# A gated cross-attention layer with a routed expert layer on one core: the choice of the next expert's rows, the scaling of results and the split of weights are laid out anew over engines and chunks

## The chip, the cores and the metric

One core of one Trainium2 chip runs the whole program in one launch. The metric is the device time of that launch in microseconds (us): the median of the runs, and for the profile the time of the one execution that the profiler recorded.

## The reference

Activations x are [32, 256, 256] (8192 tokens of width 256). First a cross-attention with 16 heads, then an expert layer, each behind a tanh gate:

```python
x = x + tanh(g_xattn) * attention(layernorm(x), ctx, ctx, Wq, bq, ..., Wo, bo)
xf = layernorm(x).reshape(8192, 256)
probs = softmax(xf @ router_w.T)                 # 8 experts
topw, topi = top_k(probs, 2)                     # weights normed to sum 1
# each expert keeps its 1280 (= 1.25 * 8192 / 8) rows of highest weight
g = disp @ wg;  u = disp @ wu                    # [1280,256] x [256,1024] per expert
eo = (silu(g) * u) @ wd                          # [1280,1024] x [1024,256]
out[row] += weight * eo                          # scatter-add of the kept rows
x = x + tanh(g_ffn) * out
```

## The kernel before, in words

`attention` computes everything up to the router weights and is not touched. `experts` does the rest with five instruction streams, each written out by hand in the order in which its engine runs it; semaphores tie them together.

The 8 experts have 1280 rows each, in 5 chunks of 256 rows, so 40 chunks. A chunk is number nn, or (e, q): expert e, q = 0 to 4. Its work:

- GpSimd (`gather`) fetches the rows of chunk nn+2 by two indirect DMAs. TensorE (`slots_to_columns`) transposes them into ps_z. ScalarE (`tokens_high`) and VectorE (`tokens_low`) split them into a half-precision high part zh and low part zl.
- TensorE `up` is done for m = 0 to 3, 24 matmuls each into ps_g and ps_u, from zh, zl and the split weights wh, wl. After each, ScalarE makes sg = silu(ps_g), VectorE hs = ps_u * sg, ScalarE hh = half(hs) (`hidden_high`, one m later, and for m = 3 at once), VectorE hl = hs - hh (`hidden_low`, likewise).
- TensorE `down`, 48 matmuls into ps_y, comes one chunk late. TensorE's order in chunk nn is: up 0, up 1, transposes of nn+1, down of nn-1, up 2, up 3.
- `weigh` scales ps_y of chunk nn-1 by the slot weights wsc (`slot_weights`) into y: on VectorE, at m = 2 of chunk nn, two instructions (L1641). GpSimd `scatter` then adds the two halves of y to the output by indirect DMAs (L1236); the second waits until the first has landed. GpSimd's order in a chunk is: gather nn+2, scatter nn-1.
- The next expert's weights come in three pieces of 1 MB. ScalarE's `split_high` (wh, L1404) runs at m = 2 of q = 0, 1, 2; VectorE's `split_low` (wl, L1632) at m = 3 of q = 0, 1, 2.

Between these lies the choice of the next expert's rows (`select` on VectorE, `help_select` on TensorE), cut into turns n = 0 to 17. Turns 0 to 10 narrow a threshold (mask, cnt on VectorE; a small matmul into ps_i sums over partitions), turns 11 and 12 compute ranks and places, turn 12 also hits and rhs (`slot_rhs`, 128x1280 in half precision, both on VectorE); turns 13 to 16 build one `hot` each, and TensorE multiplies hot by rhs in a group of 16 small matmuls (`slot_sums`, L1288); turn 17 turns the sums into the indices gidx and sidx (`slot_indices`). Turns 0 to 3 of an expert are done in chunk q = 4 of the expert two before, turns 4 + 4q + x at place x = 0 to 3 of chunk q of the expert before. The places on TensorE are: x = 0 between the halves of down, x = 1 after down, x = 2 after up 2, x = 3 after up 0 of the next chunk. On VectorE: x = 0 in m = 0, x = 1 and x = 2 in m = 1 (before and after zl), x = 3 in m = 2.

`all_pairs` runs the 4 pairs of experts: the first and the last written out, pairs 1 and 2 as a loop of two turns on every engine, so one jump back per engine, after expert 3:

```python
pair(0)
with eng.Fori(1, E // 2 - 1) as j:
    pair(j)
pair(E // 2 - 1)
```

Of the kernel before, what the change touches and what calls it, by code (L numbers as in the profile page):

```python
# [1000 lines left out]
PICKS = RADIX - 1  # L1001
LEAD = 4
TURNS = 4


def weight_pieces(n):
# [9 lines left out]
def experts(nc, dram, wsel, wts, ident, raw):  # L1016

    out_rows, rows = dram["out_rows"], dram["rows_flat"]
    with ExitStack() as es:
# [53 lines left out]
        got = [sb(f"got{n}", [P, CH, ROW]) for n in range(2)]  # L1073
        zh = [sb(f"zh{n}", [P, KC, CS], F16) for n in range(2)]
        zl = [sb(f"zl{n}", [P, KC, CS], F16) for n in range(2)]
        wsc = [sb(f"wsc{n}", [P, CH, 1]) for n in range(2)]
        sg = [sb(f"sg{n}", [P, 2, CS]) for n in range(2)]
        hs = [sb(f"hs{n}", [P, 2, CS]) for n in range(2)]
        hh = [sb(f"hh{n}", [P, FC, CS], F16) for n in range(2)]
# [61 lines left out]

        def all_pairs(eng, pair):

            pair(0)
            with eng.Fori(1, E // 2 - 1) as j:
                pair(j)
            pair(E // 2 - 1)

        def later(e):

# [34 lines left out]
        @block.gpsimd  # L1185
        def _(pool):
            fl = dict(allow_small_or_imprecise_dtypes=True)
            sel = nc.gpsimd.affine_select
            nc.gpsimd.iota(steps[:], [[1, PICKS]], base=1, channel_multiplier=0).then_inc(cp, 1)
            nc.gpsimd.memset(ones[:], 1.0).then_inc(cp, 1)  # L1190
            nc.gpsimd.memset(zero[:], 0.0).then_inc(cp, 1)
            nc.gpsimd.memset(tri[:], 1.0).then_inc(cp, 1)
            nc.gpsimd.memset(tmask[:], 1.0).then_inc(cp, 1)
            pool.wait_ge(cp, 5)
            sel(out=tri[:], in_=tri[:], compare_op=ALU.is_ge, fill=0.0, base=-1,
                pattern=[[1, P]], channel_multiplier=-1).then_inc(cp, 1)
# [26 lines left out]

            def scatter(nn, par, ep, q):


                pool.wait_ge(y_done, nn + 1)
                alone(pool)
                if q == 0 and ep == 0 and not due(nn):
                    pool.wait_ge(zero_out, 16)  # L1230
                for c in range(CH):
                    t = q * CH + c
                    if due(nn * 2 + c):
                        pool.wait_ge(added, 32 * nn + 16 * c)
                        alone(pool)
                    nc.gpsimd.indirect_dma_start(  # L1236
                        out=out_rows, out_offset=bass.IndirectOffsetOnAxis(ap=sidx[ep][:, t:t + 1], axis=0),
                        in_=y[par][:, c, :], in_offset=None, compute_op=ALU.add).then_inc(added, 16)

            pool.wait_ge(wts_in, 16)  # L1240
            gather(0, 0, 0, 0, 0)
            gather(1, 1, 0, 0, 1)

            def pair(j):
                for k in range(2 * CHUNKS):
                    ep, q = k // CHUNKS, k % CHUNKS
# [12 lines left out]

        @block.tensor  # L1260
        def _(pe):
# [30 lines left out]
            def help_select(e, n):  # L1292
# [4 lines left out]
                    totals(e)  # L1297
                elif n == ROUNDS + 1:
                    ranks(e)
                elif ROUNDS + 3 <= n < ROUNDS + 3 + OHG:  # L1300
                    slot_sums(e, n - ROUNDS - 3)

            for k in range(ROUNDS):
                sums(0, k)
# [89 lines left out]
        def _(act):  # L1394
# [3 lines left out]
            def split_high(e, ep, n):  # L1398
# [3 lines left out]
                if n == 0 and due(e - 1):  # L1402
                    act.wait_ge(y_mm, CHUNKS * (e - 1))
                nc.scalar.activation(wh[ep][:, weight_pieces(n)], raw[:, weight_pieces(n)], ACT.Copy,  # L1404
                                     scale=W_SCALE).then_inc(wh_done, 1)

            def tokens_high(nn, par):

                act.wait_ge(z_mm, nn + 1)
# [16 lines left out]
            def pair(j):  # L1426
                for k in range(2 * CHUNKS):
                    ep, q, par = k // CHUNKS, k % CHUNKS, k % 2
                    nn, e = j * (2 * CHUNKS) + k, j * 2 + ep
                    for m in range(PAIRS):  # L1430
# [5 lines left out]
                                             scale=1.0 / (Z_SCALE * W_SCALE)).then_inc(sg_done, 1)  # L1436
                        if m:
                            hidden_high(nn, par, m - 1)
                        if m == PAIRS - 1:
                            hidden_high(nn, par, m)  # L1440
                        if m == 1 and (q < CHUNKS - 1 or later(e)):
# [2 lines left out]
                            split_high(e + 1, 1 - ep, q)  # L1444

            all_pairs(act, pair)

        @block.vector
        def _(dve):
# [68 lines left out]
                nc.vector.scalar_tensor_tensor(out=pe_x[:], in0=tile_i[:], scalar=-float(LO), in1=pos_i[:], op0=ALU.mult,  # L1518
                                               op1=ALU.add).then_inc(place, 1)

            def slot_rhs(e):

                dve.wait_ge(place, 7 * e + 6)
                nc.vector.tensor_tensor(hits[:], je_x[:].unsqueeze(2).to_broadcast([P, T, HI]),  # L1524
                                        slot_j[:].unsqueeze(1).to_broadcast([P, T, HI]), ALU.is_equal).then_inc(hits_done, 1)
                dve.wait_ge(hits_done, e + 1)
                if due(e):
                    dve.wait_ge(hot_used, OHG * e)
                nc.vector.tensor_tensor(rhs[:], hits[:], tok_v[:].unsqueeze(2).to_broadcast([P, T, HI]),
                                        ALU.mult).then_inc(rhs_done, 1)  # L1530

            def hot_group(e, g):

                if g == 0:
# [29 lines left out]
            def select(e, ep, n):  # L1564
# [11 lines left out]
                    tiles_before(e)  # L1576
                elif n == ROUNDS + 2:
                    places(e)
                    slot_rhs(e)
                elif n < ROUNDS + 3 + OHG:  # L1580
                    hot_group(e, n - ROUNDS - 3)
                elif n == ROUNDS + 3 + OHG:
                    slot_indices(e, ep)

            def low_quarter(k):
# [10 lines left out]

            dve.wait_ge(cp, C_STEPS)
            nc.vector.tensor_scalar(first[:], steps[:], BITS * (ROUNDS - 1), None, ALU.logical_shift_left).then_inc(cand_set, 1)
            for n in range(ROUNDS + 4 + OHG):
                if n == ROUNDS + 1:  # L1600
                    dve.wait_ge(cp, CONSTS)
                select(0, 0, n)
# [14 lines left out]

            def slot_weights(nn, par, e):

                if due(nn - 1):  # L1620
                    dve.wait_ge(y_done, nn - 1)
                nc.vector.tensor_scalar(wsc[par][:], got[par][:, :, bass.ds(e + D, 1)], g_out[:, 0:1], None,
                                        ALU.mult).then_inc(wsc_done, 1)

            tokens_low(0, 0)
# [2 lines left out]
            def split_low(e, ep, n):  # L1628
# [6 lines left out]
            def weigh(nn, par):  # L1635

                dve.wait_ge(y_mm, nn + 1)
                if due(nn - 1):
                    dve.wait_ge(added, 32 * (nn - 1))
                for c in range(CH):  # L1640
                    last = nc.vector.tensor_scalar(y[par][:, c, :], ps_y[par][:, c * D:(c + 1) * D], wsc[par][:, c, :],  # L1641
                                                   None, ALU.mult)
                last.then_inc(y_done, 1)

            def hidden_low(nn, par, m):

# [4 lines left out]
            def pair(j):  # L1651
                for k in range(2 * CHUNKS):
# [9 lines left out]
                    for m in range(PAIRS):  # L1662
# [20 lines left out]
                        if m == 2 and due(nn):  # L1683
                            weigh(nn - 1, 1 - par)
                        if m == 2 and (q < CHUNKS - 1 or later(e)):
                            slot_weights(nn + 1, 1 - par, e if q < CHUNKS - 1 else e + 1)
                        if m == 3 and q < PREP and later(e):
                            split_low(e + 1, 1 - ep, q)
                        if m == PAIRS - 1:
                            hidden_low(nn, par, m)  # L1690

            all_pairs(dve, pair)
            weigh(E * CHUNKS - 1, 1)


def block_program(nc, x, ctx_t, g_xattn, g_ffn, wq, bq, wk, bk, wv, bv, wo, bo, router, wg, wu, wd, out):
# [53 lines left out]
```

## Time and profile before

| | us |
|---|---|
| median of 3 runs (1437.59 to 1441.93) | 1441.63 |
| the profiled execution, device time | 1446.32 |
| its span, first to last instruction | 1444.6 |
| TensorE busy (share of the span) | 1291.9 (89%) |
| VectorE busy | 1020.8 (71%) |
| ScalarE busy | 709.1 (49%) |
| GpSimd busy | 479.8 (33%) |

The span is what the trace covers; the device time is 1.7 us more. Busy time of TensorE counts overlapping matmuls once and their ends are modelled, so small gaps between matmuls are read from their start times.

### The profile page before, as it was taken

How to read it: one execution, taken by the hardware profiler on the slowest of the kernel's cores; microseconds unless marked ns; L12 is line 12 of the kernel's file. 1: busy time of each engine (PE TensorE's matmuls, PEld its weight loads, DVE VectorE, ACT ScalarE, POOL GpSimd, SP SyncE). 2: the span in 40 equal slices, each digit the busy share in tenths (PEclk: the TensorE clock that was granted, in tenths of full speed). 3: DMA queues.
4: the chain of work that ended last, by engine and by line, in shares of the span. 5: the costliest groups of instructions: out<-in, count | busy, mean ns of one | idle time of the engine just before them, and what ended most of it. 6: DMA issues, size and time to landing. Idle time of an engine off the chain costs nothing.

```text
span 1444.6 us, 34790 instructions
## 1 busy us (share of the span) xinstructions
PE 1291.9 (89%) x12560; PEld 971.4 (67%) x12560; DVE 1020.8 (71%) x1898; ACT 709.1 (49%) x1162; POOL 479.8 (33%) x575
## 2 busy tenths in 40 slices
PE   3899999999999999973179999999989999999995
PEld 2455555556666655542168888888878888888884
DVE  1787877777777777726878787877857788685441
ACT  2477777777777777752033233433323333333331
POOL 5133344444444344322012332333333333332222
PEclk9899999999999999985579999999999999999998
DMA  3245545444454545334123232232322323221112
GB/s 109 75 106 133 137 123 138 140 141 141 140 140 137 139 139 134 105 128 103 62 85 81 34 93 60 60 89 33 94 59 56 89 34 92 58 40 33 31 24 22
DMA packets 156370, 131.33 MB, mean 91 GB/s; under 512 B 32736, under 2 KB 143200, under 8 KB 156256
## 3 DMA queue, kind: packets, MB, share of 16 engines
q1 hardware_dynamic: 139744, 107.67, 26.4%
q0 software_dynamic: 15360, 21.31, 9.0%
q8 instruction: 76, 1.25, 0.4%
q10 hardware_dynamic: 1152, 0.79, 0.2%
q14 instruction: 38, 0.31, 0.1%
HBM read 71.38 MB, written 28.70 MB: 69 GB/s over the span
## 4 chain that ended last, share of the span: by engine, by line
PE 39%; DVE 9%; issue 3%; ACT 1%; DMA 0%; POOL 0%; DVEq 0%; ACTq 0%; POOLq 0%
PE ps_y L1348 12%; PE ps_g L1334 12%; PE ps_u L1334 12%; DVE hl L1648 1%; DVE hs L1668 1%; PE ps_i L1288 1%; DVE mask L1466 1%; ACT sg L1435 1%; DVE hits L1524 1%; DVE hot L1539 1%; PE ps_z L1318 1%; DVE cnt L1471 1%; DVE wl L1591 1%; DVE y L1641 0%; ACT wh L1404 0%
## 5 line engine op out<-in xcount | busy, mean ns | idle before, releaser
L918 DVE TENSOR_REDUCE mx<-ps_s 128x4 f32<-128x1024 f32 x256 | 312.3, 1220 | 113.8 <-PE ps_s L554 113.6
L1435 ACT ACTIVATE sg<-ps_g 128x512 f32<-128x512 f32 x160 | 95.3, 596 | 425.2 <-PE ps_u L1334 425.2
L748 ACT ACTIVATE pT<-ps_k 128x1024 f32<-128x1024 f32 x256 | 260.3, 1017 | 79.2 <-PE ps_k L569 78.8
L1236 POOL DMA_INDIRECT out_rows<-y,sidx x80 | 135.6, 1695 | 428.1 <-issue 157.3
L1668 DVE SCALAR_TENSOR_TENSOR hs<-ps_u,sg 128x512 f32<-128x512 f32 x160 | 110.2, 689 | 157.1 <-ACT sg L1435 156.5
L1348 PE MATMUL ps_y<-wh,hh 128*128 128x256 f16 x640 | 175.3, 274 | 6.5 <-DVE hl L1648 6.5
L1334 PE MATMUL ps_g<-zh,wh 128*128 128x256 f16 x640 | 176.4, 276 | 3.7 <-issue 2.4
L1334 PE MATMUL ps_g<-zh,wl 128*128 128x256 f16 x640 | 176.2, 275 | 2.3 <-issue 2.3
L1334 PE MATMUL ps_u<-zh,wh 128*128 128x256 f16 x640 | 176.2, 275 | 0.0
L1334 PE MATMUL ps_g<-zl,wh 128*128 128x256 f16 x640 | 176.1, 275 | 0.0
L1334 PE MATMUL ps_u<-zl,wh 128*128 128x256 f16 x640 | 176.1, 275 | 0.0
L1334 PE MATMUL ps_u<-zh,wl 128*128 128x256 f16 x640 | 176.1, 275 | 0.0
L1348 PE MATMUL ps_y<-wh,hl 128*128 128x256 f16 x640 | 175.2, 274 | 0.0
L1348 PE MATMUL ps_y<-wl,hh 128*128 128x256 f16 x640 | 175.2, 274 | 0.0
L583 PE MATMUL ps_v<-pT,va 128*32 128x256 f32 x2048 | 139.2, 390 | 1.1 <-ACT pT L748 1.1
L1220 POOL DMA_INDIRECT got<-rows,gidx x80 | 84.7, 1059 | 107.4 <-DVE sidx L1561 58.5
L1424 ACT CAST hh<-hs 128x512 f16<-128x512 f32 x160 | 98.1, 613 | 33.6 <-DVE hs L1668 33.6
L554 PE MATMUL ps_s<-ka,qa 48*128 48x256 f16 x1024 | 99.9, 273 | 15.2 <-DVE mx L918 6.7
L569 PE MATMUL ps_k<-qa,ka 49*128 49x256 f16 x1024 | 101.7, 277 | 12.7 <-ACT pT L748 9.8
L1648 DVE TENSOR_TENSOR hl<-hs,hh 128x512 f16<-128x512 f32 x160 | 109.3, 683 | 1.6
L503 POOL TENSOR_TENSOR ve<-mv,eps_sb 128x2 f32<-128x2 f32 x32 | 6.3, 196 | 274.5 <-DVE mv L975 274.5
L569 PEld LDWEIGHTS ps_k<-qa,ka 49*128 49x128 f16 x1024 | 29.4, 94 | 90.5 <-issue 46.4
(177 smaller groups left out, 2628.9 us busy)
## 6 DMA issues: line engine op xcount, KB each, us to landing
xt<-in_x SPq DMA_DIRECT2D x32, 256.0 KB, 4.1
cT<-in_ctx SPq DMA_DIRECT2D x32, 256.0 KB, 2.9
qa<-qh SPq DMA_DIRECT2D x128, 64.0 KB
ka<-kh SPq DMA_DIRECT2D x128, 64.0 KB, 2.6
xr<-in_x SPq DMA_DIRECT2D x32, 256.0 KB, 2.7
rb<-rinv SPq DMA_DIRECT2D x32, 256.0 KB
out_rows<-x SPq DMA_DIRECT2D x32, 256.0 KB, 2.3
rows<-zr SPq DMA_DIRECT2D x32, 256.0 KB, 2.5
```

What stands on the lines that cost most here:

```text
L554: last = nc.tensor.matmul(ps_s[:, a * 512 + c * S:a * 512 + (c + 1) * S], qa[rB][lo:lo + KROWS, t, c * P:(c + 1) * P], ka[rB][lo:lo + KROW ...
L569: last = nc.tensor.matmul(ps_k[:, a * 512 + c * S:a * 512 + (c + 1) * S], ka[rC][lo:lo + KROWS + 1, t, c * P:(c + 1) * P], qa[rC][lo:lo + ...
L583: last = nc.tensor.matmul(ps_v[g // 2][32 * j:32 * j + 32, (g % 2) * S:(g % 2 + 1) * S], va[:, rr, g % 2, c, value_slot(s), :], pT[:, (s / ...
L748: nc.scalar.activation(pT[:, t % NPT, :, :, :].rearrange("p a c q -> p (a c q)"), ps_k[:], ACT.Exp, scale=SM_SCALE / M_SCALE).then_inc(p_d ...
L918: nc.vector.tensor_reduce(mx[:, t // 4, :, :, t % 4].rearrange("p c a -> p a c"), ps_s[:].rearrange("p (a c k) -> p a c k", a=KC, c=TC), A ...
L1236: nc.gpsimd.indirect_dma_start(out=out_rows, out_offset=bass.IndirectOffsetOnAxis(ap=sidx[ep][:, t:t + 1], axis=0), in_=y[par][:, c, :], i ...
L1334: last = nc.tensor.matmul(bank[:, h * CS:(h + 1) * CS], w[:, a:a + P], zz[:, c, :], start=(k == 0), stop=(k == len(terms) - 1))
L1348: last = nc.tensor.matmul(ps_y[par][:, c * D:(c + 1) * D], hx[:, f, c * P:(c + 1) * P], w[:, a:a + D], start=(k == 0), stop=(k == len(term ...
L1424: nc.scalar.copy(hh[par][:, 2 * m:2 * m + 2, :], hs[m % 2][:]).then_inc(hh_done, 1)
L1435: nc.scalar.activation(sg[m % 2][:], ps_g[m % 2][:].rearrange("p (c q) -> p c q", c=2), ACT.Silu, scale=1.0 / (Z_SCALE * W_SCALE)).then_in ...
L1648: nc.vector.tensor_tensor(hl[par][:, 2 * m:2 * m + 2, :], hs[m % 2][:], hh[par][:, 2 * m:2 * m + 2, :], ALU.subtract).then_inc(hl_done, 1)
L1668: nc.vector.scalar_tensor_tensor(out=hs[m % 2][:], in0=ps_u[m % 2][:].rearrange("p (c q) -> p c q", c=2), scalar=H_SCALE / (Z_SCALE * W_SC ...
```

## The change

- The loop over pairs becomes straight code on every engine.
- `weigh` moves to ScalarE, at m = 3 of the chunk between hh of m = 2 and hh of m = 3, with the scale taken from wsc; wsc gets three buffers, and `slot_weights` waits for an older y.
- rhs = hits * tok_v moves from VectorE to GpSimd (`slot_values`), in chunk q = 2 after that chunk's gather and ahead of its scatter; `slot_hits` on VectorE keeps the other half.
- The four groups of `slot_sums` and `slot_indices` come one turn later (14 to 17, and 18).
- `split_low` runs at (q, m) = (1, 3), (3, 1), (3, 3) instead of (0, 3), (1, 3), (2, 3).

```diff
+LOW_AT = ((1, 3), (3, 1), (3, 3))
...
-            pair(0)
-            with eng.Fori(1, E // 2 - 1) as j:
+            for j in range(E // 2):
                 pair(j)
-            pair(E // 2 - 1)
...
+            def slot_values(e):
+
+                pool.wait_ge(hits_done, e + 1)
+                if due(e):
+                    pool.wait_ge(hot_used, OHG * e)
+                nc.gpsimd.tensor_tensor(rhs[:], hits[:], tok_v[:].unsqueeze(2).to_broadcast([P, T, HI]),
+                                        ALU.mult).then_inc(rhs_done, 1)
...
+                    if q == 2 and later(e):
+                        slot_values(e + 1)
                     if due(nn):
                         q1 = (q - 1) % CHUNKS
                         scatter(nn - 1, (k - 1) % 2, ep if q else 1 - ep, q1)
...
-                elif ROUNDS + 3 <= n < ROUNDS + 3 + OHG:
-                    slot_sums(e, n - ROUNDS - 3)
+                elif ROUNDS + 4 <= n < ROUNDS + 4 + OHG:
+                    slot_sums(e, n - ROUNDS - 4)
...
+            def weigh(nn, par):
+
+                act.wait_ge(y_mm, nn + 1)
+                act.wait_ge(wsc_done, nn + 1)
+                if due(nn - 1):
+                    act.wait_ge(added, 32 * (nn - 1))
+                for c in range(CH):
+                    last = nc.scalar.activation(y[par][:, c, :], ps_y[par][:, c * D:(c + 1) * D], ACT.Copy,
+                                                scale=wsc[nn % 3][:, c, :])
+                last.then_inc(y_done, 1)
...
+                        if m == 3 and due(nn):
+                            weigh(nn - 1, 1 - par)
                         if m == PAIRS - 1:
                             hidden_high(nn, par, m)
...
-                if due(nn - 1):
-                    dve.wait_ge(y_done, nn - 1)
-                nc.vector.tensor_scalar(wsc[par][:], got[par][:, :, bass.ds(e + D, 1)], g_out[:, 0:1], None,
+                if due(nn - 2):
+                    dve.wait_ge(y_done, nn - 2)
+                nc.vector.tensor_scalar(wsc[nn % 3][:], got[par][:, :, bass.ds(e + D, 1)], g_out[:, 0:1], None,
...
-                        if m == 3 and q < PREP and later(e):
-                            split_low(e + 1, 1 - ep, q)
+                        if (q, m) in LOW_AT and later(e):
+                            split_low(e + 1, 1 - ep, LOW_AT.index((q, m)))
```

On GpSimd, from the scatter of chunk (0, 0) to that of chunk (0, 1), before:

```order
225 L1236 DMA out_rows<-y,sidx 8320x256 [waits y_done,zero_out]
226 L1236 DMA out_rows<-y,sidx 8320x256 [waits added]
227 L1220 DMA got<-rows,gidx 128x264 [waits z_mm,wsc_done]
228 L1220 DMA got<-rows,gidx 128x264
229 L1236 DMA out_rows<-y,sidx 8320x256 [waits y_done,added]
230 L1236 DMA out_rows<-y,sidx 8320x256 [waits added]
```

and now, with the multiplication between them:

```order
226 L1235 DMA out_rows<-y,sidx 8320x256 [waits y_done,zero_out]
227 L1235 DMA out_rows<-y,sidx 8320x256 [waits added]
228 L1219 DMA got<-rows,gidx 128x264 [waits z_mm,wsc_done]
229 L1219 DMA got<-rows,gidx 128x264
230 L1244 TENSOR_TENSOR rhs<-hits,tok_v 128x1280 [waits hot_used,hits_done]
231 L1235 DMA out_rows<-y,sidx 8320x256 [waits y_done,added]
232 L1235 DMA out_rows<-y,sidx 8320x256 [waits added]
```

The first two rows are the scatter of chunk (0, 0), issued in chunk (0, 1); rhs for expert 1 stands behind it and behind the two gathers of chunk (0, 4).

On VectorE, m = 2 and 3 of chunk (0, 1) and then hits in chunk (0, 2), before (the first wl is piece 1 of expert 1):

```order
586 L1641 TENSOR_SCALAR y<-ps_y,wsc 128x256 [waits y_mm]
587 L1641 TENSOR_SCALAR y<-ps_y,wsc 128x256
588 L1622 TENSOR_SCALAR wsc<-got,g_out 128x2 [waits y_done]
589 L1668 SCALAR_TENSOR_TENSOR hs<-ps_u,sg 128x512 [waits hl_done,sg_done]
590 L1648 TENSOR_TENSOR hl<-hs,hh 128x512 [waits hh_done]
591 L1632 SCALAR_TENSOR_TENSOR wl<-raw,wh 128x2048 [waits wh_done]
592 L1648 TENSOR_TENSOR hl<-hs,hh 128x512 [waits hh_done]
...
601 L1524 TENSOR_TENSOR hits<-je_x,slot_j 128x1280 [waits place]
602 L1529 TENSOR_TENSOR rhs<-hits,tok_v 128x1280 [waits hot_used,hits_done]
603 L1668 SCALAR_TENSOR_TENSOR hs<-ps_u,sg 128x512 [waits hl_done,sg_done]
```

and now (wl is piece 0):

```order
583 L1643 TENSOR_SCALAR wsc<-got,g_out 128x2
584 L1679 SCALAR_TENSOR_TENSOR hs<-ps_u,sg 128x512 [waits hl_done,sg_done]
585 L1659 TENSOR_TENSOR hl<-hs,hh 128x512 [waits hh_done]
586 L1653 SCALAR_TENSOR_TENSOR wl<-raw,wh 128x2048 [waits wh_done]
587 L1659 TENSOR_TENSOR hl<-hs,hh 128x512 [waits hh_done]
...
596 L1551 TENSOR_TENSOR hits<-je_x,slot_j 128x1280 [waits rhs_done,place]
597 L1679 SCALAR_TENSOR_TENSOR hs<-ps_u,sg 128x512 [waits hl_done,sg_done]
```

y is gone from the stream, wl of piece 0 stands where wl of piece 1 stood, and hits is followed at once by hs.

On ScalarE, one chunk's m = 2 and m = 3 now (chunk (3, 2)):

```order
665 L1457 ACTIVATE sg<-ps_g 128x512 [waits hs_done,gu_mm]
666 L1446 CAST hh<-hs 128x512 [waits hs_done]
667 L1415 ACTIVATE wh<-raw 128x2048 [waits raw_in_2]
668 L1457 ACTIVATE sg<-ps_g 128x512 [waits hs_done,gu_mm]
669 L1446 CAST hh<-hs 128x512 [waits hs_done]
670 L1425 ACTIVATE y<-ps_y,wsc 128x256 [waits added,wsc_done,y_mm]
671 L1425 ACTIVATE y<-ps_y,wsc 128x256
672 L1446 CAST hh<-hs 128x512 [waits hs_done]
```

y stands behind hh of m = 2, and hh of m = 3 behind y.

## Rows read from the trace of the kernel before

**Rows 1.** Busy time 729 to 1432 us: PE, PEld, DVE, ACT, POOL (x count), PEclk, DMA, GB/s.

```profile
729.00:1432.00 703.00, 680.25 (x6458) 600.76 (x6456) 497.73 (x1006) 236.68 (x380) 213.09 (x154) 0.99 0.27 59
```

**Rows 2.** The chain that ended last, halves of down in four chunks: start, us, what.

```profile
1064.57 2.62 PE ps_y L1348 x24
1088.70 2.62 PE ps_y L1348 x24
...
1158.55 2.62 PE ps_y L1348 x24
1174.81 2.62 PE ps_y L1348 x24
```

**Rows 3.** TensorE in order of time, at the loop's jump: start, took, what, [idle before].

```profile
1077.55 0.28 PE L1334 MATMUL ps_g<-zh,wh 128*128 128x256 f16 x1 [2.43 <-issue]
...
1080.59 0.37 PE L1334 MATMUL ps_g<-zh,wl 128*128 128x256 f16 x1 [2.32 <-issue]
```

**Rows 4.** The waits from 740 us on: who waited for whom, total, times, longest.

```profile
DVE base L1546 <- PE ps_i L1288: 12.2, 7, 1.7
PE ps_i L1288 <- DVE hot L1539: 7.5, 7, 1.2
PE ps_y L1348 <- DVE hl L1648: 6.5, 7, 2.8
```

**Rows 5.** TensorE in order of time, chunk (5, 2): the first group of small matmuls.

```profile
1214.83 0.67 PE L1288 MATMUL ps_i<-rhs,hot 128*64 128x20 f16 x16 [1.18 <-DVE hot L1539]
```

**Rows 6.** ScalarE in order of time, chunk (5, 1), m = 3: hh of m = 2.

```profile
1203.27 0.61 ACT L1424 CAST hh<-hs 128x512 f16<-128x512 f32 x1
```

**Rows 7.** VectorE in order of time, chunk (5, 1), m = 2, to chunk (5, 2), m = 0.

```profile
1202.09 0.86 DVE L1641 TENSOR_SCALAR y<-ps_y,wsc 128x256 f32<-128x256 f32 x2
1204.62 2.28 DVE L1632 SCALAR_TENSOR_TENSOR wl<-raw,wh 128x2048 f16<-128x2048 f32 x1
...
1209.42 1.49 DVE L1524 TENSOR_TENSOR hits<-je_x,slot_j 128x1280 f16<-128x1280 f16 x1
1210.94 1.49 DVE L1529 TENSOR_TENSOR rhs<-hits,tok_v 128x1280 f16<-128x1280 f16 x1
```

**Rows 8.** GpSimd in order of time, over the same chunks.

```profile
1203.97 1.61 POOL L1236 DMA_INDIRECT out_rows<-y,sidx  x1 [6.44 <-issue]
1208.57 1.58 POOL L1236 DMA_INDIRECT out_rows<-y,sidx  x1 [2.98 <-PE ps_z L1318]
1210.45 1.35 POOL L1220 DMA_INDIRECT got<-rows,gidx  x1 [0.30 <-issue]
1212.11 1.17 POOL L1220 DMA_INDIRECT got<-rows,gidx  x1 [0.30 <-issue]
```

**Rows 9.** Two GpSimd instructions that began while VectorE ran wl or hl, in order of time.

```profile
751.59 1.90 POOL L1220 DMA_INDIRECT got<-rows,gidx  x1 [0.30 <-issue]
...
750.38 2.29 DVE L1632 SCALAR_TENSOR_TENSOR wl<-raw,wh 128x2048 f16<-128x2048 f32 x1
...
1188.27 2.06 POOL L1236 DMA_INDIRECT out_rows<-y,sidx  x1 [6.72 <-issue]
...
1188.16 0.68 DVE L1648 TENSOR_TENSOR hl<-hs,hh 128x512 f16<-128x512 f32 x1
```

**Rows 10.** Groups by line: xcount, busy us, mean ns of one, idle before.

```profile
L729 ACT ACTIVATE q<-ps_p,bq_sb 128x256 f32<-128x256 f32 x64 | 26.9, 470 | 48.3 <-PE ps_p L671 48.3
...
L1220 POOL DMA_INDIRECT got<-rows,gidx x80 | 84.7, 1059 | 107.4 <-DVE sidx L1561 58.5 <-issue 25.5 <-DVE wsc L1622 23.4
L498 POOL TENSOR_TENSOR xb<-xr,bo_g 128x512 f32<-128x512 f32 x32 | 52.1, 1627 | 0.0
L465 POOL TENSOR_TENSOR ql<-q,qh 128x512 f16<-128x512 f32 x32 | 37.1, 1159 | 79.0 <-DVE qh L925 79.0
```

**Rows 11.** TensorE at the last down: in the chain that ended last, and in order of time.

```profile
1424.30 7.07 PE ps_y L1348 x48
...
1424.30 0.39 PE L1348 MATMUL ps_y<-wh,hh 128*128 128x256 f16 x1 [2.79 <-DVE hl L1648]
```

More of the change, by code:

```diff
@@ L1075, in experts @@
         zl = [sb(f"zl{n}", [P, KC, CS], F16) for n in range(2)]
-        wsc = [sb(f"wsc{n}", [P, CH, 1]) for n in range(2)]
+        wsc = [sb(f"wsc{n}", [P, CH, 1]) for n in range(3)]
         sg = [sb(f"sg{n}", [P, 2, CS]) for n in range(2)]
@@ L1238, in scatter @@
                         in_=y[par][:, c, :], in_offset=None, compute_op=ALU.add).then_inc(added, 16)
+            def slot_values(e):
[4 more added lines that the diff above has]
+                                        ALU.mult).then_inc(rhs_done, 1)
+            pool.wait_ge(cp, CONSTS)
+            slot_values(0)
             pool.wait_ge(wts_in, 16)
@@ L1446, in _ @@
             all_pairs(act, pair)
+            weigh(E * CHUNKS - 1, 1)
         @block.vector
@@ L1519, in places, with slot_hits @@
                                                op1=ALU.add).then_inc(place, 1)
-            def slot_rhs(e):
+            def slot_hits(e):
                 dve.wait_ge(place, 7 * e + 6)
+                if due(e):
+                    dve.wait_ge(rhs_done, e)
                 nc.vector.tensor_tensor(hits[:], je_x[:].unsqueeze(2).to_broadcast([P, T, HI]),
                                         slot_j[:].unsqueeze(1).to_broadcast([P, T, HI]), ALU.is_equal).then_inc(hits_done, 1)
[L1526 to L1530, printed above, removed]
             def hot_group(e, g):
@@ L1578, in select @@
                     places(e)
-                    slot_rhs(e)
+                    slot_hits(e)
                 elif n < ROUNDS + 3 + OHG:
                     hot_group(e, n - ROUNDS - 3)
-                elif n == ROUNDS + 3 + OHG:
+                elif n == ROUNDS + 4 + OHG:
                     slot_indices(e, ep)
@@ L1598, in _ @@
             nc.vector.tensor_scalar(first[:], steps[:], BITS * (ROUNDS - 1), None, ALU.logical_shift_left).then_inc(cand_set, 1)
-            for n in range(ROUNDS + 4 + OHG):
+            for n in range(ROUNDS + 5 + OHG):
                 if n == ROUNDS + 1:
@@ L1633, in split_low @@
                                                op0=ALU.mult, op1=ALU.subtract).then_inc(wl_done, 1)
[L1635 to L1643, printed above, removed]
             def hidden_low(nn, par, m):
@@ L1682, in pair @@
                             select_now(2)
-                        if m == 2 and due(nn):
-                            weigh(nn - 1, 1 - par)
                         if m == 2 and (q < CHUNKS - 1 or later(e)):
                             slot_weights(nn + 1, 1 - par, e if q < CHUNKS - 1 else e + 1)
-                        if m == 3 and q < PREP and later(e):
-                            split_low(e + 1, 1 - ep, q)
+                        if (q, m) in LOW_AT and later(e):
+                            split_low(e + 1, 1 - ep, LOW_AT.index((q, m)))
                         if m == PAIRS - 1:
@@ L1692, in _ @@
             all_pairs(dve, pair)
-            weigh(E * CHUNKS - 1, 1)
 def block_program(nc, x, ctx_t, g_xattn, g_ffn, wq, bq, wk, bk, wv, bv, wo, bo, router, wg, wu, wd, out):
```

## The prediction

> **What bounds the kernel now.** I began with the windows by stretch. From 729 us to 1432 us the 40 chunks of the experts run: TensorE is busy 680 of 703 us at a granted clock of 0.99, VectorE 498, ScalarE 237, GpSimd 213 [rows 1]. Nothing of the change lies before 680 us. In this stretch only what makes TensorE wait costs time, and work taken off the other engines is worth only the waits that it ends. A half of down is 24 matmuls in 2.62 us [rows 2], 0.109 us each at the full clock (2.4 GHz), and that pace holds wherever there is no wait. So I looked for the places where it breaks.
>
> There are four kinds.
>
> - **The jump of the loop.** In the chain that ended last, down of one chunk follows that of the chunk before by 16.26 us (1158.55 to 1174.81), but by 24.13 us where the loop jumps (1064.57 to 1088.70) [rows 2]: 7.9 us more. In order of time two waits for nothing but issue stand there, 2.43 and 2.32 us [rows 3]; the remaining 3 us are matmuls at half clock behind them.
> - **hl, before down.** TensorE waits for hl seven times, 6.5 us [rows 4]. The longest, 2.8 us, is the last down of the program [rows 11]; the other six are chunks with q = 1, 3.7 us, where hl of m = 3 stood behind wl of piece 0 in the fullest chunk of VectorE.
> - **hot, before the first group of small matmuls**, in q = 2: seven times, 7.5 us, none over 1.2 [rows 4].
> - **The tail**, where 2.79 us of idle time are followed by a down of 7.07 us in place of 2 x 2.62 = 5.24 [rows 11, 2]: the clock had fallen to its lower level (1.2 GHz), worth 1.8 us.
>
> **The change, part by part.**
>
> *Straight code.* It takes the jump away: -7.9 us. Pairs 0 and 3 are straight code already and show no such wait, so I count nothing for the longer program.
>
> *y to ScalarE, wl moved.* Chunk q = 0 loses y (0.86 us) and wl (2.28 us) [rows 7] from VectorE, more than the waits of 3.7 / 6 = 0.6 us there: -3.7 us. wl in q = 1, m = 3 is as before, where down did not wait. ScalarE is busy a third of the time; two y cost there what the nearest row shows, 0.47 us each from PSUM in the same shape [rows 10], and chunk by chunk this hides behind up. In the last chunk nothing covers it: y stands between hh of m = 2 and hh of m = 3, and hl, down and all that follows wait for it, at most 0.9 us; hh waited a little there anyway, so +0.7.
>
> *Groups one turn later.* hot of turn 13 is made where it was, while its group has moved from the end of down to the end of up 2, 2.6 us later, and the longest wait was 1.2. The seven waits end: -7.5 us.
>
> *rhs on GpSimd.* What is late next is rhs. Up to now VectorE made it right after hits in 1.49 us [rows 7], early enough. On GpSimd it stands behind a chain, which I follow for chunks (5, 1) and (5, 2).
>
> 1. hh of m = 2 ends at 1203.27 + 0.61 = 1203.9 [rows 6]; two y of 0.47 end at 1204.8. Before, y ended at 1202.09 + 0.86 = 1202.95 [rows 7].
> 2. The scatter began 1.0 us after y, at 1203.97 [rows 8]; so it begins at 1205.8. But now VectorE is in the middle of wl, 1204.62 to 1206.90 [rows 7], with 1.1 us to go. A gather that began at 751.59 with 1.08 us of wl left took 1.90 us, against a mean of 1.06 [rows 9, 10]; a scatter that began at 1188.27 with 0.57 us of hl left took 2.06 us, against 1.61 for the one at 1203.97, under which no such instruction ran at the start [rows 8, 9]. Both were held about as long as VectorE's instruction lasted. I add 1.0: 1205.8 + 1.6 + 1.0 = 1208.4.
> 3. The second scatter waits for the first to land, 3.0 us, then 1.6 us: 1213.0. Two gathers and their gaps took 3.1 us behind it (1210.15 to 1213.28) [rows 8]: 1216.1.
> 4. rhs itself. No row has it on GpSimd. Its nearest are two-input instructions of 512 elements at 1.16 us with a half-precision output (L465) and 1.63 us (L498) [rows 10]; for 1280 elements that is 2.9 and 4.1 us. The floor is VectorE's own 1.49. I take 2.9, as L465 is the nearer in its types: 1219.0.
> 5. TensorE wants it when up 2 is over. Down ended at 1214.83 - 1.18 = 1213.65 [rows 5], up 2 takes 2.6: 1216.3.
>
> TensorE then waits 2.7 us in every expert but the last: 7 x 2.7 = +18.9 us. By the bounds the wait is between 0.3 us (rhs in 1.49, the scatter not held) and 3.9 us (4.1).
>
> *The clock behind that wait.* An idle time of 2.79 us was followed by the lower clock and cost 1.8 us [rows 11]; the seven of up to 1.2 us by none, since the stretch has 0.99 [rows 1, 4]. 2.7 us is nearest to the first. I take five falls of seven, 5 x 1.8 = +9.0 us, with 0 and 12.6 as bounds.
>
> *The start.* Before the first chunk the choice for expert 0 runs alone, and rhs is on its path once. GpSimd's 2.9 us begin where VectorE's 1.49 did, but VectorE goes on with hot beside them. +0.4 us, between 0 and 2.9 - 1.49 = 1.4.
>
> **Sum:** -7.9 - 3.7 - 7.5 + 18.9 + 9.0 + 0.7 + 0.4 = +9.9 us, 1446.3 to 1456.2 for the profiled execution. That execution is 4.7 us above the median; the same difference on the median gives 1451.5 us.
>
> **A rule weighed.** For step 2 the rows say that a scatter is held while VectorE reads two inputs from SBUF. The Trainium skill, in "SBUF — State Buffer", section "Who interferes with whom", says that such an instruction holds only the shared read interface, against a GpSimd instruction that reads SBUF, and infers that writing descriptors needs the write interface and so is not held. By that rule step 2 loses its 1.0 us, which is the second rival below: 1435.5 us by the rule, 1451.5 by the rows. The trace of before does not agree: the gather held 0.84 us beside wl and the scatter held 0.45 beside hl both write descriptors.
>
> **The rivals.**
>
> - *The wait is there, the clock stays up.* +18.9 without the 9.0: +0.9 us, 1442.5. For it: TensorE's wait follows and precedes dense work, unlike the tail. Against: the tail's idle time was as long. 15%.
> - *The scatter is not held.* The chain ends 1.0 us sooner, TensorE waits 1.7 us, 11.9 in all, and with no fall of the clock the sum is -6.1 us, 1435.5; this is the side faster than before. With two falls it is -2.5, 1439. All else being -19.1 + 0.7 + 0.4 = -18.0, it decides from a wait of 2.0 us down: -18.0 + 7 x 2.0 = -4.0. Against it stand the holds of [rows 9]. 22%, of which 17 faster by over 0.3%.
> - *rhs comes in time.* The scatter is not held and rhs takes nearly what VectorE took: TensorE waits 7 x 0.3 us, and the sum is -15.9, 1426 (1425.7). Against: every two-input row of GpSimd is slower per element than VectorE's. 13%.
> - *Something else is slower still.* slot_indices now waits for a group behind down (it waited 12.2 us in seven times before [rows 4], some 4 us each now), with two wl of 2.28 us behind it before the next down, and five hs and hl of 0.7 us each [rows 9]. Between that group and that down TensorE has four ups, 10.5 us; VectorE has 8.1 us and slot_indices. If it runs over by 1 us seven times, or straight code stalls as the jump did, the sum is about +17, 1459. 8%.
>
> **The numbers.** Forecast 42%, rivals 15, 22, 13 and 8. About 0.3% (4.3 us) is what a measurement of this kernel can tell from no change. Slower: 42 + 8 = 50%. Within: 15 + 5 = 20%. Faster: 17 + 13 = 30%. The likeliest case alone runs from 1447 (a wait of 2.3 us, four falls: -18.0 + 16.1 + 7.2) to 1463 (3.9 us, seven falls: -18.0 + 27.3 + 12.6). The range over all cases is 1430 to 1460: it leaves out the third rival and the upper end of the first case.
>
> **What would show it.** In the profile after: no wait for issue near 1078 us; no wait of TensorE for hot in q = 2 and none for hl but the last; instead "ps_i waits for POOL rhs" seven times with 2.7 us each; the scatter of q = 0 chunks taking 2.6 us beside wl, rhs 2.9 us; half clock behind most of these waits. The prediction is wrong if those seven waits are below 2 us (scatter or rhs shorter than I said), if the clock stays at its upper level through them, or if TensorE waits for hl in q = 4.

## The result, and the profile after the change

| | before | after |
|---|---|---|
| median of 4 runs each, us | 1441.78 (1437.59 to 1442.68) | 1471.92 (1465.67 to 1473.68) |
| ratio | 1 | 1.0207, 95% interval 1.0170 to 1.0244 |
| profiled execution, us | 1446.3 | 1470.75 |
| its span, us | 1444.6 | 1469.0 |
| its mean granted clock | 0.953 | 0.944 |
| start of the first up, us | 728.76 | 728.87 |

Slower by 2.1%, 30.1 us, where +9.9 was forecast; outside the range. Everything happens in the stage of the experts, whose first matmul starts 0.1 us later than before. The windows by stage (columns as in [rows 1]), first the stage, then four pieces of one chunk of it:

```profile
729.00:1456.00 727.00, 689.65 (x6458) 607.49 (x6457) 465.56 (x919) 262.79 (x460) 249.85 (x161) 0.97 0.26 57
...
872.00:878.00 6.00, 4.26 (x32) 3.29 (x33) 1.36 (x2) 0.00 (x0) 1.69 (x1) 0.50 0.09 25
878.60:886.00 7.40, 7.40 (x80) 6.55 (x78) 3.89 (x6) 3.66 (x8) 1.78 (x1) 1.00 0.17 18
...
861.00:862.00 1.00, 1.00 (x11) 0.90 (x10) 0.97 (x4) 0.86 (x2) 0.00 (x0) 1.00 0.85 344
862.00:863.00 1.00, 1.00 (x11) 0.89 (x10) 1.00 (x2) 0.00 (x0) 0.00 (x0) 1.00 1.01 410
863.00:864.00 1.00, 1.00 (x12) 0.89 (x10) 1.00 (x2) 0.00 (x0) 0.00 (x0) 1.00 1.09 321
```

The stage is 24 us longer than [rows 1] with the same 6458 matmuls. VectorE gave off 32 us of work and ScalarE and GpSimd took 26 and 37, and none of that shows in the time by itself. What does is 37 us in which TensorE is idle (727 - 690; 23 before) and a granted clock of 0.97 for 0.99. The waits from 740 us on:

```profile
POOL out_rows L1235 <- DMA out_rows<-y,sidx: 150.6, 39, 6.1
...
DVE base L1567 <- PE ps_i L1299: 31.3, 7, 4.5
PE ps_i L1299 <- POOL rhs L1244: 30.0, 7, 5.2
...
PE ps_y L1359 <- DVE hl L1659: 3.2, 1, 3.2
```

Against [rows 4]: hot and six of the seven hl are gone, and so is the jump of [rows 3]. In their place stands rhs, seven times, 30.0 us: 5.24, 5.23, 3.78, 3.66, 5.23, 3.79 and 3.03. The chain behind one of them, chunks (1, 1) and (1, 2), in order of time on ScalarE, VectorE, SyncE, GpSimd, VectorE again and TensorE:

```profile
856.03 0.85 ACT L1425 ACTIVATE y<-ps_y,wsc 128x256 f32<-128x256 f32 x2
...
856.87 2.29 DVE L1653 SCALAR_TENSOR_TENSOR wl<-raw,wh 128x2048 f16<-128x2048 f32 x1
...
859.25 0.37 SPq L1013 DMA_DIRECT2D raw<-in_L_ffn_wg  x1
...
857.82 2.83 POOL L1235 DMA_INDIRECT out_rows<-y,sidx  x1 [7.14 <-ACT y L1425]
865.86 2.55 POOL L1235 DMA_INDIRECT out_rows<-y,sidx  x1 [5.21 <-DMA out_rows<-y,sidx]
868.71 1.01 POOL L1219 DMA_INDIRECT got<-rows,gidx  x1 [0.30 <-issue]
870.02 1.29 POOL L1219 DMA_INDIRECT got<-rows,gidx  x1 [0.30 <-issue]
871.34 2.35 POOL L1244 TENSOR_TENSOR rhs<-hits,tok_v 128x1280 f16<-128x1280 f16 x1
...
865.75 1.22 DVE L1560 TENSOR_TENSOR hot<-slot_p,pe_x 128x1024 f16<-128x1024 f16 x1
...
873.74 0.66 PE L1299 MATMUL ps_i<-rhs,hot 128*64 128x20 f16 x9 [5.23 <-POOL rhs L1244]
```

Read it downwards; the last row ends with its view, and the group goes on to 16 matmuls, here and below. y ends at 856.88 and the scatter begins 0.94 us later, beside wl: 2.83 us for [rows 8]'s 1.61. At 859.25, when wl is done, SyncE issues the next load of 1 MB, while the scatter is still being written. From 861 to 864 us the DMA engines are full, at up to 410 GB/s (windows above), and the scatter lands 5.21 us after its end. The second scatter began 0.11 us behind a hot and took 2.55 for [rows 8]'s 1.58. rhs ends at 873.69, TensorE has idled 5.23 us, and the clock stands at 0.50 just behind it and at 1.00 from 878.6 on.

The same five instructions in the last such chunk, where no load follows wl since the last expert's weights are all in:

```profile
1311.46 2.83 POOL L1235 DMA_INDIRECT out_rows<-y,sidx  x1 [7.18 <-ACT y L1425]
1317.43 1.75 POOL L1235 DMA_INDIRECT out_rows<-y,sidx  x1 [3.14 <-DMA out_rows<-y,sidx]
1319.49 2.00 POOL L1219 DMA_INDIRECT got<-rows,gidx  x1 [0.31 <-issue]
1321.79 0.97 POOL L1219 DMA_INDIRECT got<-rows,gidx  x1 [0.30 <-issue]
1322.79 2.35 POOL L1244 TENSOR_TENSOR rhs<-hits,tok_v 128x1280 f16<-128x1280 f16 x1
...
1325.19 0.36 PE L1299 MATMUL ps_i<-rhs,hot 128*64 128x20 f16 x6 [3.03 <-POOL rhs L1244]
```

The landing takes 3.14 us and TensorE waits 3.03. In the other six the landing took 6.06, 5.21, 5.07, 4.94, 5.43 and 5.06.

Such a load is no novelty: before, SyncE issued one of the same size in the same place. But the scatter was earlier. Before the change, SyncE near chunk (5, 1), and the windows of 1 us there:

```profile
1207.00 0.38 SPq L1012 DMA_DIRECT2D raw<-in_L_ffn_wu  x1
...
1206.00:1207.00 1.00, 1.00 (x12) 0.90 (x10) 1.00 (x2) 0.00 (x0) 0.00 (x0) 1.00 0.95 105
1207.00:1208.00 1.00, 1.00 (x11) 0.92 (x10) 1.00 (x2) 0.00 (x0) 0.00 (x0) 1.00 0.18 26
1208.00:1209.00 1.00, 1.00 (x11) 0.92 (x10) 0.81 (x6) 1.00 (x2) 0.43 (x1) 1.00 0.67 127
1209.00:1210.00 1.00, 1.00 (x12) 0.90 (x10) 0.97 (x4) 0.60 (x2) 1.00 (x1) 1.00 0.90 373
```

The scatter ended at 1205.58, its data went at 105 GB/s before 1207, and the load's followed from 1208 on. There the load is issued 1.4 us behind the scatter's end (1.4 to 1.6 in the six experts that have such a load); after the change 1.4 us ahead of it (859.25 against 860.65).

### The profile page after: what moved, and what is told of

Read it like the earlier page. It is cut to its first block, busy times and chain, and to the rows that moved or that the text cites. A ratio compares the mean times of both kernels' runs of the same rounds, so it can differ in the third digit from the quotient of the medians.

```text
span 1469.0 us, 34179 instructions
## 1 busy us (share of the span) xinstructions
PE 1300.4 (89%) x12560; PEld 978.5 (67%) x12560; DVE 992.4 (68%) x1810; ACT 734.6 (50%) x1242; POOL 519.9 (35%) x583
## 4 chain that ended last, share of the span: by engine, by line
PE 38%; DMA 5%; POOL 3%; issue 2%; ACT 2%; DVE 1%; POOLq 0%; DVEq 0%
PE ps_g L1345 12%; PE ps_u L1345 12%; PE ps_y L1359 11%; DMA out_rows<-y,sidx 4%; PE ps_i L1299 1%; POOL got L1219 1%; POOL rhs L1244 1%; PE ps_z L1329 1%; ACT wh L1415 1%; POOL out_rows L1235 1%; ACT hh L1446 1%; ACT y L1425 0%; DMA got<-rows,gidx 0%; ACT sg L1457 0%; DVE mask L1491 0%
## 5 line engine op out<-in xcount | busy, mean ns | idle before, releaser
L1235 POOL DMA_INDIRECT out_rows<-y,sidx x80 | 150.9, 1886 | 402.8 <-ACT y L1425 229.1
L1345 PE MATMUL ps_g<-zh,wh 128*128 128x256 f16 x640 | 179.8, 281 | 1.3 <-DVE zl L1635 1.3
L1345 PE MATMUL ps_g<-zl,wh 128*128 128x256 f16 x640 | 179.8, 281 | 0.0
L1345 PE MATMUL ps_g<-zh,wl 128*128 128x256 f16 x640 | 179.8, 281 | 0.0
L1659 DVE TENSOR_TENSOR hl<-hs,hh 128x512 f16<-128x512 f32 x160 | 117.8, 736 | 7.6 <-ACT hh L1446 7.0
L1219 POOL DMA_INDIRECT got<-rows,gidx x80 | 89.8, 1122 | 91.1 <-DVE sidx L1582 40.0
```

Source lines behind the costliest of these rows:

```text
L1219: nc.gpsimd.indirect_dma_start(out=got[par][:, c, :], out_offset=None, in_=rows, in_offset=bass.IndirectOffsetOnAxis(ap=gidx[ep][:, t:t + ...
L1235: nc.gpsimd.indirect_dma_start(out=out_rows, out_offset=bass.IndirectOffsetOnAxis(ap=sidx[ep][:, t:t + 1], axis=0), in_=y[par][:, c, :], i ...
L1345: last = nc.tensor.matmul(bank[:, h * CS:(h + 1) * CS], w[:, a:a + P], zz[:, c, :], start=(k == 0), stop=(k == len(terms) - 1))
L1659: nc.vector.tensor_tensor(hl[par][:, 2 * m:2 * m + 2, :], hs[m % 2][:], hh[par][:, 2 * m:2 * m + 2, :], ALU.subtract).then_inc(hl_done, 1)
```

## The experiments

The theory after the result: TensorE waits for rhs because y is late; a late y meets wl (scatter held) and the load (landing slow); and each wait costs the clock besides. Rival causes were GpSimd's rhs being slow in itself, and the straight code or the later groups costing something. All edits are made to the kernel after the change unless it is said otherwise. Ratios are to the kernel before, run on the same chip (1438.67 us there for the first four, 1440.13 for the other four).

**rhs back on VectorE**, right behind hits, for expert 0 as well; all else stays.

```diff
-            pool.wait_ge(cp, CONSTS)
-            slot_values(0)
...
-                    if q == 2 and later(e):
-                        slot_values(e + 1)
...
+                dve.wait_ge(hits_done, e + 1)
+                if due(e):
+                    dve.wait_ge(hot_used, OHG * e)
+                nc.vector.tensor_tensor(rhs[:], hits[:], tok_v[:].unsqueeze(2).to_broadcast([P, T, HI]),
+                                        ALU.mult).then_inc(rhs_done, 1)
```

> The changed kernel with the multiplication rhs = hits * tok_v back on VectorE, right behind hits; all else as changed. If the whole loss is the wait of TensorE for GpSimd's rhs (30.0 us in seven waits, and the half clock behind each), the seven waits are gone, the clock stays up from 740 us to the last down, and the time is that of before less the jump (7.9), the waits for hl (3.7) and for hot (7.5), plus about 1 at the end: 1442 - 18 = 1424 us, between 1420 and 1428. If straight code, or slot_indices behind down, cost something of their own, it stays above 1432.

Measured 1420.93 us, 0.9878 (0.9859 to 0.9898). TensorE's waits from 740 us on, all of them:

```profile
PE ps_y L1355 <- DVE hl L1661: 3.2, 1, 3.2
PE ps_z L1325 <- DMA got<-rows,gidx: 0.2, 1, 0.2
```

Moving this one instruction per expert back takes the whole loss away, and what is left of the change is a gain of 17.7 us. The scatters are as late as in the change (held 2.83 us, landings 5.1 to 6.0 in six experts) and TensorE waits for none of it, as nothing on its path stands behind them.

**The load held back** until rhs of that expert is done.

```diff
+                            if n == 0 and due(e):
+                                sp.wait_ge(rhs_done, e + 1)
+                                alone(sp)
                             load_weights(sp, dram, raw, e + 1, n, raw_in[n])
```

> The changed kernel, but the load of the next expert's first weight piece (1 MB) waits until rhs is done; wl stays at (1, 3). If that load is what makes the first scatter of q = 0 land in 5.0 to 6.1 us in place of 3.0 in six of seven experts, the landing goes back to 3.0 to 3.2 in all, each wait of TensorE for rhs falls by 2 to 3 us to about 2.0 to 2.4 us, as in the last expert but one of the changed kernel (3.03, where no load follows) or less, and the time falls by 7 x 2 = 14 us to about 1456, to 1446 if the clock also stays up. If the landing is slow for another reason (y written later by ScalarE, the held scatter itself), nothing changes: 1472.

Measured 1455.46 us, 1.0122 (1.0102 to 1.0141). GpSimd in order of time, chunks (1, 1) and (1, 2), and TensorE's waits:

```profile
850.15 2.83 POOL L1238 DMA_INDIRECT out_rows<-y,sidx  x1 [7.16 <-ACT y L1428]
855.94 1.93 POOL L1238 DMA_INDIRECT out_rows<-y,sidx  x1 [2.96 <-DMA out_rows<-y,sidx]
...
PE ps_i L1302 <- POOL rhs L1247: 21.3, 7, 3.1
```

The landings took 2.96 to 3.26 us in all seven, so the load is what stretched them; the waits are 3.03 to 3.06 in all seven, more than the 2.0 to 2.4 expected. The hold of 2.83 stays.

**wl of piece 0 back in q = 0**, so that none runs, and no load is issued, beside that scatter.

```diff
-LOW_AT = ((1, 3), (3, 1), (3, 3))
+LOW_AT = ((0, 3), (3, 1), (3, 3))
```

> The changed kernel with LOW_AT = ((0, 3), (3, 1), (3, 3)): wl of piece 0 back in q = 0, so neither wl nor a weight load lies on the scatter in q = 1. If VectorE's wl holds that scatter (2.83 us) and the load behind it slows the landing, the scatter takes 1.6 to 1.8 us and lands in 3.0, and TensorE's wait for rhs falls from 4.3 us to 4.3 - 1.2 - 2.1 = 1.0 us or so: 7 x 3.3 = 23 us and most of the clock's falls with it (7 x 1.8 = 12), 1472 - 23 - 12 = 1437, between 1432 and 1446. If the chain is long by ScalarE's late y and rhs itself alone, the wait stays above 3 us and the time above 1465.

Measured 1439.32 us, 0.9996 (0.9980 to 1.0011). The same two views:

```profile
854.33 1.78 POOL L1235 DMA_INDIRECT out_rows<-y,sidx  x1 [3.66 <-ACT y L1425]
859.19 2.47 POOL L1235 DMA_INDIRECT out_rows<-y,sidx  x1 [3.08 <-DMA out_rows<-y,sidx]
...
PE ps_i L1299 <- POOL rhs L1244: 13.4, 7, 3.4
```

The scatter takes 1.78 and the wait 1.66 in six experts (3.43 in the first), not 1.0: the second scatter now meets a hot each time and takes 2.4 to 2.6 us. That is the second rival's wait of 1.7 us made real; with three falls of the clock it comes out at no change.

**The kernel before with its loop written out**, nothing else.

```diff
-            pair(0)
-            with eng.Fori(1, E // 2 - 1) as j:
+            for j in range(E // 2):
                 pair(j)
-            pair(E // 2 - 1)
```

> The kernel before with the loop over pairs written out and nothing else. If the jump costs what the trace shows, two waits for issue and the slow clock behind them are gone: 1442 - 8 = 1434 us, 1432 to 1436, and nothing else moves. If straight code pays for instruction supply elsewhere, it stays at 1442.

Measured 1432.17 us, 0.9951 (0.9934 to 0.9969), -6.5 us. The waits for issue are gone; those for hot (7.1 us in 7) and hl (5.7 in 7) are close to [rows 4].

**y back on VectorE** at m = 2, rhs left on GpSimd.

```diff
-                        if m == 3 and due(nn):
-                            weigh(nn - 1, 1 - par)
...
+                        if m == 2 and due(nn):
+                            weigh(nn - 1, 1 - par)
```

(the first two lines are ScalarE's, the last two VectorE's, with its old instruction in `weigh`; the `weigh` of the last chunk moves likewise)

> The changed kernel with y back on VectorE at m = 2 and only that; rhs stays on GpSimd, wl at (1, 3). If the late y is what sets the chain off (1.9 us later itself, and so into wl, 1.2, and into the weight load, 2.1), the scatter of q = 0 begins before wl, takes 1.6 us and lands before or early in the load; the chain is back at 1213.3 on the clock of chunk (5, 2) and rhs (2.35 us) ends near 1215.7, ahead of the 1216.3 at which TensorE asks: no or almost no wait, 1421 to 1426 us. If rhs behind two gathers and a scatter is too late by itself, TensorE still waits over 1.5 us each time and the time is 1435 or more.

Measured 1419.51 us, 0.9855 (0.9830 to 0.9880). GpSimd, VectorE and TensorE in order of time, chunks (1, 1) and (1, 2):

```profile
843.01 1.61 POOL L1235 DMA_INDIRECT out_rows<-y,sidx  x1 [5.58 <-DVE y L1659]
847.73 1.57 POOL L1235 DMA_INDIRECT out_rows<-y,sidx  x1 [3.11 <-PE ps_z L1329]
...
852.97 2.35 POOL L1244 TENSOR_TENSOR rhs<-hits,tok_v 128x1280 f16<-128x1280 f16 x1
...
852.62 3.79 DVE L1557 TENSOR_TENSOR hot<-slot_p,pe_x 128x1024 f16<-128x1024 f16 x1
...
855.11 0.27 PE L1345 MATMUL ps_u<-zh,wl 128*128 128x256 f16 x1
855.37 0.39 PE L1299 MATMUL ps_i<-rhs,hot 128*64 128x20 f16 x7
```

GpSimd's rhs costs TensorE next to nothing once y is early. The scatter begins ahead of wl and isn't held; SyncE's load is issued at 846.12, 1.5 us behind its end, and the landing takes 3.1; rhs ends at 855.32, just as up 2 does, and the group starts 0.05 us later, in all seven experts, so there is no slack. VectorE does pay: a hot beside rhs takes 3.79 us for 1.22, which it has room for. So neither "rhs is slow on GpSimd" nor "y is late" costs anything alone that these runs can tell. The two together do, by about 50 us where wl of piece 0 stands in q = 1, and by about 20 (0.9996 against 0.9855) where it stands in q = 0.

**TensorE kept busy**: 24 matmuls of no use (2.6 us) between up 2 and the group in q = 2.

```diff
                     up(nn, par, ep, 2)
+                    if q == 2 and later(e):
+                        if due(nn - 1):
+                            pe.wait_ge(y_done, nn - 1)
+                        for _ in range(24):
+                            nc.tensor.matmul(ps_y[par][:, 0:CS], ones[:], zh[par][:, 0, :], start=True, stop=True)
```

> The changed kernel with 24 extra matmuls (128 x 256, into the half of ps_y that is free, overwritten later) ahead of the first group in q = 2, 2.6 us of work inside the wait of 3.0 to 5.2 us; the result is the same. The wait for rhs as such is not shorter. If the rest of the loss (21 us of the 51 between this kernel and the one with rhs on VectorE) is the half clock behind the waits, the clock stays up in most or all of them and the time falls by 12 to 20 us, to 1452 to 1460. If the rest is something else, it stays at 1472 or grows.

Measured 1459.73 us (1450.76 to 1464.95), 1.0116 (1.0066 to 1.0165). TensorE's wait for rhs, and the window around the one of expert 1 (869.97, 1.13 us):

```profile
PE ps_i L1299 <- POOL rhs L1244: 11.6, 7, 2.6
...
862.00:878.00 16.00, 14.87 (x157) 12.96 (x156) 10.95 (x12) 5.86 (x9) 7.67 (x5) 1.00 0.14 27
```

11.6 us of waits and 7 x 2.6 = 18.3 of useless matmuls are the 30 us of idle time of the change, so only the clock differs: it fell behind two waits (of the three of 2.6 us) instead of seven. The ratio is 0.9 points lower, some 13 us; in the profiled executions the stage is 8.6 us shorter (731.6 for 740.2). That part of the loss is the clock's.

**rhs ahead of the gathers** of q = 2 in GpSimd's order.

```diff
+                    if q == 2 and later(e):
+                        slot_values(e + 1)
                     if q < CHUNKS - 2:
...
-                    if q == 2 and later(e):
-                        slot_values(e + 1)
```

> The changed kernel with rhs ahead of the two gathers of q = 2 on GpSimd instead of behind them. The two gathers with their gaps took 2.6 to 2.9 us, so the waits of 5.2, 3.7 and 3.0 become some 2.5, 1.2 and 0.5 us (30 to about 11 us in all), and the clock falls at most three times: 1472 - 19 - 15 = 1438 us, 1434 to 1444. If the chain ahead of the gathers (scatter and landing) were not the cause, moving rhs would take the whole wait away: 1421.

Measured 1438.16 us, 0.9990 (0.9970 to 1.0011). The waits are 13.1 us in 6, and the clock fell behind four of them, where three at most were expected. rhs begins 2.0 us after the second scatter began in expert 1 (5.5 after the change) but takes 2.91 us, of which the first 0.55 lie beside the end of that scatter's own record, and the landing of 5.0 to 6.4, in six of the seven, still stands in front of it.

**Both back on VectorE**: straight code, the later groups and the moved wl are what is left of the change.

```diff
...
-            weigh(E * CHUNKS - 1, 1)
...
+            weigh(E * CHUNKS - 1, 1)
...
+                nc.vector.tensor_tensor(rhs[:], hits[:], tok_v[:].unsqueeze(2).to_broadcast([P, T, HI]),
+                                        ALU.mult).then_inc(rhs_done, 1)
...
```

(some lines of the edits of the first and the fifth experiment together; the two `weigh` lines are ScalarE's and VectorE's)

> The changed kernel with both y and rhs back on VectorE: straight code, later groups and moved wl remain. Against the kernel with rhs alone back (1420.9) it tells what y on ScalarE is worth: if VectorE has room, nothing but the tail, where hh of m = 3 no longer stands behind y: 1420.5, between 1419 and 1422. If VectorE is too full with y, waits for hl or hot come back: 1424 or more.

Measured 1418.23 us, 0.9837 (0.9805 to 0.9868): the lowest median, not clear of the two kernels with one of them back (intervals up to 0.9898 and 0.9880), 22 us under the kernel before on its chip, and by the two ratios 3.7 points, some 53 us, under the changed one. TensorE's longest wait from 740 us on is the last hl, 2.8 us.

## Why the prediction was wrong

The direction and the mechanism held: seven waits of TensorE for GpSimd's rhs in q = 2, with the clock falling behind them, in place of the waits that the change ended. The size was a third of what came. Term by term:

| term | predicted, us | measured, us |
|---|---|---|
| jump, hl, hot, y in the last chunk | -7.9 - 3.7 - 7.5 + 0.7 = -18.4 | -20.7 (rhs back on VectorE, profiled executions), -17.7 (medians) |
| seven waits for rhs | +18.9 | +30.0 |
| clock behind them | +9.0 | +15.0 (profiled executions), +17.8 (medians) |
| start | +0.4 | +0.1 between the two profiles |
| sum | +9.9 | +24.4 (profiled executions), +30.1 (medians) |

The clock's term is what is left: from the first up to the end of the span the changed kernel took 1469.0 - 728.87 = 740.1 us and the one with rhs on VectorE 1418.4 - 723.25 = 695.1, 45.0 less, of which 30.0 are waits. By the medians, of different chips, it is 30.1 + 17.7 - 30.0 = 17.8. The +0.1 of the start says little: the first up started at 720.4 to 728.9 us in the ten kernels' profiles, in no order of the changes. From the end of the first hits to the first up it is 19.1 us with rhs on VectorE and 19.7 with it on GpSimd, so the term is +0.6.

**The step that failed is step 3 of the chain: "the second scatter waits for the first to land, 3.0 us".** Summed over the seven experts against the steps as predicted:

| step | predicted | measured | difference over 7 |
|---|---|---|---|
| 1: two y | 0.94 | 0.85 | -0.6 |
| 2: first scatter, held by wl | 2.6 | 2.83 to 2.91 | +1.7 |
| 3: its landing | 3.0 | 34.9 in 7, 4.99 each | **+13.9** |
| 3: second scatter | 1.6 | 13.0 in 7, 2.33 and 2.55 in two | +1.8 |
| 3: two gathers and gaps | 3.1 | 20.3 in 7 | -1.4 |
| 4: rhs | 2.9 | 2.35 | -3.9 |
| sum | | | +11.5, and the waits are +11.1 |

I took 3.0 us from rows in which the scatter's data had gone before the load's. I moved the scatter's end to 1208.4 and left wl where it was, so by my own steps SyncE's load, at 1207.0, came to lie 1.4 us ahead of it; I did not follow that queue. The kernel with the load held back shows it alone: the landing is 3.0 to 3.3 us again and the waits are 21.3 for 30.0. It also shows what step 3 was worth otherwise: 3.03 us each, near the 2.7 forecast, because rhs was priced 0.55 too high, which nearly pays for the two scatters (0.23 and 0.33 too low in chunk (1, 2)); the gathers took 0.5 more.

**The clock's term was mis-sized, in count and in price.** "I take five falls of seven, 5 x 1.8": it fell behind all seven, and three of the falls were longer than the one that gave the 1.8. Behind a wait TensorE works without a gap, so what the granted clock of a stretch lacks is time lost. The 8 us behind the waits in chunks (1, 2) and (2, 2) of the change, behind that in chunk (1, 2) with the load held back, and behind that in chunk (3, 2) with the useless matmuls (columns as in [rows 1]):

```profile
873.74:881.74 8.00, 8.00 (x64) 6.47 (x64) 2.68 (x5) 2.35 (x5) 0.00 (x0) 0.71 0.01 2
964.28:972.28 8.00, 8.00 (x57) 6.25 (x58) 2.94 (x5) 1.70 (x4) 0.00 (x0) 0.61 0.00 0
...
863.88:871.88 8.00, 8.00 (x76) 6.44 (x77) 3.67 (x6) 2.63 (x6) 0.11 (x1) 0.79 0.41 133
...
1047.56:1055.56 8.00, 8.00 (x56) 6.20 (x57) 2.44 (x4) 1.70 (x4) 0.00 (x0) 0.60 0.01 3
```

With the load held back it is 0.79 behind all seven waits: 0.21 x 8 = 1.7 us a fall. The stage says the same: 33.5 us more than with rhs on VectorE, 12.2 more than its 21.3 of waits, 1.7 each (1.9 by the medians). In the change it is 0.79 four times and 0.71, 0.61 and 0.66, together 14.9 us, which is the 15.0 of the table. With the useless matmuls both falls were long, 0.60 and 0.61, 3.2 and 3.1 us; the stage has 36.5 - 29.9 = 6.6 us for the two. Why one fall is longer than another stays open; the length of the wait doesn't decide it, as the wait of 5.24 us was followed by 0.79 and that of 3.78 by 0.61.

What was right. **The hold of step 2**: 2.83 us beside wl, 1.61 where y is early. The Trainium skill, in "SBUF — State Buffer", section "Who interferes with whom", infers that writing descriptors isn't held by a VectorE `tensor_tensor`, which takes only the shared read interface. The second scatter beside hot, a `tensor_tensor`, took 2.55 us for 1.57, and so did not bear that out, nor did the seven scatters beside wl, a `scalar_tensor_tensor` that also reads two inputs from SBUF; the measurement decides. **rhs** took 2.35 us, between the floor of 1.49 and the 2.9 that I took from L465; the row was near in type but dear by 0.55. **The ended waits** ended; the rival by which slot_indices and the wl behind it would be late did not come: slot_indices waited 31.3 us in seven for its group (12.2 before), and TensorE never waited for hl but at the end. **y in the last chunk** was put at 0.7; the last wait for hl is 3.2 us where y is on ScalarE and 2.8 where it is on VectorE, +0.4. From the first up to the end the two kernels with rhs on VectorE took 695.1 and 694.8 us, with y on ScalarE and on VectorE, but the clock's fall behind that last wait differed between them as well, so no more can be read from it.

Of the rivals, "the clock stays up" and "the scatter is not held" are out. "rhs comes in time" is what the change would have been with y on VectorE: 0.9855, better than the 1426 us that it was given.

## What to carry to other kernels

When a step is delayed, move in the chain not only its own end but all that now falls on the other side of it: here a late scatter crossed a 1 MB load which it had preceded by 1.4 us or more, and the landing went from 3 to 5 us or more. An operation may go to another engine if everything in front of it there has slack; two moves that are each free (y to ScalarE, rhs to GpSimd) cost about 50 us together because the one feeds the queue in which the other stands. Price a wait of TensorE of some 3 us in dense work as the wait plus a likely fall of the clock, 1.7 to 3.2 us in this kernel.

## What the runs showed of the hardware

- **A scatter lands late behind a load.** Landing of a q = 0 chunk's first scatter, in the first seven experts of all ten kernels: 2.90 to 3.26 us where a 1 MB load is issued 1.4 to 1.6 us behind its end or not near it, 4.9 to 6.4 where it is issued 1.4 us ahead of its end, in four kernels. One landing of 4.65 (first expert, wl back in q = 0) had no such load within 8 us and stays unexplained.
- **GpSimd and VectorE hold each other, both ways.** A scatter was held when it began beside wl. In [rows 7, 8] it is wl that begins 0.65 us into the scatter, and neither is held: 1.61 and 2.28 us. The other way round, VectorE's hl took 3.02 us, for 0.68 otherwise, when GpSimd's rhs began 0.11 us into it; VectorE, then GpSimd, in order of time, after the change:

```profile
1233.94 3.02 DVE L1659 TENSOR_TENSOR hl<-hs,hh 128x512 f16<-128x512 f32 x1
...
1234.05 2.35 POOL L1244 TENSOR_TENSOR rhs<-hits,tok_v 128x1280 f16<-128x1280 f16 x1
```

  The Trainium skill, in "SBUF — State Buffer", section "Who interferes with whom", says that a VectorE instruction with two inputs in SBUF contends with a GpSimd instruction that reads SBUF; these two rows agree.
- **The clock behind short waits.** It fell to its lower level (1.2 GHz) behind all fifteen waits for rhs of 3.0 us or more, behind two of three of 2.6 us, and behind none for rhs or hot up to 1.2 us; of six waits of 1.66 us two had a fall behind them, of five of 2.3 to 2.6 (rhs ahead of the gathers) four. Before the last down a wait of 2.79 us was followed by a fall in two kernels (before, both back on VectorE) and by none in two others (straight code alone, y back on VectorE), where the next 8 us have a granted clock of 1.00. So the length of a wait of 1.7 to 2.8 us doesn't tell by itself whether the clock falls.
